# A four-layer graph network on one core: row loads of the third layer's scatter regrouped, and the geometry gather written straight to where it is kept

**Profiler page.** One profiled execution on the slowest core, in us unless ns is written; L12 is line 12 of the kernel. 1 busy time (PEld: TensorE's weight loads), 2 busy tenths in 40 slices (PEclk: granted clock), 3 DMA queues, 4 the chain that ended last, 5 costly groups with the idle time before them and its releaser, 6 DMA issues.

```text
span 2814.5 us, 35520 instructions
## 1 busy us (share of the span) xinstructions
PE 1677.6 (60%) x7305; PEld 1294.1 (46%) x7305; DVE 2096.1 (74%) x4139; ACT 518.5 (18%) x1857; POOL 2088.0 (74%) x2256
## 2 busy tenths in 40 slices
PE   0100110044435988589999996655379868777774
PEld 0000000044432655377777775444245558777673
DVE  8899878888886888699999997555653449666662
ACT  0100100233322222112222222000043331111111
POOL 7777777677776775688888882777777757777776
PEclk9999995555555565555555555555575659778886
DMA  2322222477751443111111111222122221000000
GB/s 51 61 46 60 62 58 32 116 159 149 163 121 35 97 92 90 37 24 28 28 28 28 28 28 23 38 39 39 31 38 47 48 45 21 17 17 19 19 19 12
DMA packets 409140, 147.28 MB, mean 52 GB/s; under 512 B 326774, under 2 KB 382985, under 8 KB 409064
## 3 DMA queue, kind: packets, MB, share of 16 engines
q1 hardware_dynamic: 326896, 67.79, 12.1%
q0 software_dynamic: 62720, 39.11, 9.1%
q10 hardware_dynamic: 19448, 39.59, 4.2%
HBM read 67.42 MB, written 66.20 MB: 47 GB/s over the span
## 4 chain that ended last, share of the span: by engine, by line
POOL 39%; issue 28%; DVE 16%; DMA 8%; PE 6%; DVEq 1%; POOLq 1%; ACT 1%; SPq 1%; ACTq 0%
POOL row L628 15%; POOL row L658 14%; POOL out L641 9%; DVE late L1848 5%; DVE msg L1858 3%; DMA row<-edge_x,win 3%; DMA row<-states,win 2%; PE bank L825 1%; DVE msg L1855 1%; PE bank L854 1%; PE bank L837 1%; PE bank L815 1%; PE bank L974 1%; DMA res_g<-idx_s 1%; DVE early L1752 1%
## 5 line engine op out<-in xcount | busy, mean ns | idle before, releaser
L628 POOL DMA_INDIRECT row<-states,win x784 | 747.8, 954 | 230.3 <-issue 216.9
L658 POOL DMA_INDIRECT row<-in_x,win x392 | 399.5, 1019 | 118.3 <-issue 117.4
L1752 DVE TENSOR_TENSOR_SCAN early<-flag,early,bank 32x512 f32<-32x512 f32 x192 | 242.0, 1260 | 149.3 <-DMA flag<-cont_d 75.3
L757 PE MATMUL bank<-ident,early 128*128 128x128 f32 x116 | 38.6, 445 | 389.6 <-DVEq L1516 329.1
L628 POOL DMA_INDIRECT row<-res_g,win x196 | 209.3, 1068 | 74.9 <-issue 53.3
L641 POOL DMA_INDIRECT out<-row,win_p x196 | 211.0, 1077 | 58.6 <-issue 54.2
L628 POOL DMA_INDIRECT row<-edge_x,win x196 | 209.4, 1068 | 58.5 <-issue 51.0
L641 POOL DMA_INDIRECT out<-early,win_p x196 | 194.9, 994 | 58.7 <-issue 57.3
L854 PE MATMUL bank<-centring,early 32*128 32x32 f32 x1176 | 232.5, 350 | 0.0
L854 PEld LDWEIGHTS bank<-centring,early 32*128 32x128 f32 x1176 | 220.8, 276 | 20.4 <-issue 18.6
L974 PE MATMUL bank<-late,zs 128*128 128x128 f32 x1568 | 217.3, 306 | 0.2
(11 more groups left out here) (372 smaller groups left out, 3881.3 us busy)
## 6 DMA issues: line engine op xcount, KB each, us to landing
flag<-cont_d SPq DMA_DIRECT2D x196, 64.0 KB
states<-early SPq DMA_DIRECT2D x49, 256.0 KB
row<-states,win POOLq DMA_INDIRECT x784
kept_g<-in_x ACTq DMA_DIRECT2D x39, 320.0 KB, 3.6
states<-kept_g ACTq DMA_DIRECT2D x39, 320.0 KB
out<-kept_g ACTq DMA_DIRECT2D x39, 320.0 KB
kept<-row SPq DMA_DIRECT2D x147, 64.0 KB
row<-in_x,win POOLq DMA_INDIRECT x392
```

The lines of the kernel that those rows point to most:

```text
L628: pool.indirect_dma_start(dest, None, tab, bass.IndirectOffsetOnAxis(win[:, turn, j, slot, c:c + 1], 0))\
L658: pool.indirect_dma_start(row[:, s, c, j * F:(j + 1) * F], None, x, bass.IndirectOffsetOnAxis(win[:, turn, j, s, c:c + 1], 0))\
L1752: v.tensor_tensor_scan(agg[:, s, :], flag[:, s, :], bank(s)[0:F, :], 0.0 if first else agg[:, (s - 1) % FEW, GE - 1:GE], ALU.mult, ALU.add)\
```

**Timings so far.**

| what | value |
|---|---|
| time, median of 3 (lowest to highest) | 2815.07 us (2809.38 to 2815.22) |
| the profiled execution's own time, and its span | 2816.72 us, 2814.5 us |
| mean granted TensorE clock | 0.653 |
| busy: PE, DVE, ACT, POOL | 1677.6, 2096.1, 518.5, 2088.0 us |
| chain that ended last: POOL, issue, DVE, DMA, PE | 39%, 28%, 16%, 8%, 6% |
| L628, geometry gathers `row<-res_g` x196 | 209.3 us busy, 1068 ns each, 74.9 us idle before |
| L641, scatters `out<-row` x196 | 211.0 us busy, 1077 ns each, 58.6 us idle before |

**Reference program.**

```python
x = _layernorm(x + _L0_gnn_ref(x, edge_index, ...))                           # attention over edges grouped by src
x = _layernorm(x + _L1_gnn_ref(x, edge_weight, edge_attr_3, edge_index, ...)) # radial and spherical coupling, summed by dst
x = _layernorm(x + _L2_gnn_ref(x, edge_index, ...))                           # attention over edges grouped by dst
x = _layernorm(x + _L3_gnn_ref(x, edge_attr_3, edge_index, ...))              # spherical harmonics, summed by dst
```

**Modification.** The geometry is no longer gathered into `row` and copied: GpSimd gathers each chunk straight into `kept_g`, in a loop written out in full, after it has waited for the base's stores, which read from the same memory. SyncE loses the 49 copies.

The rows to be scattered are loaded sixteen chunks (four groups) at a time, into one of three column ranges of `row` in turn, so that twelve groups have room. SyncE waits only for the scatters of three loads before. The flags and the results of that stage stand one step later in the program, and the stage on SyncE and on GpSimd is written out in full where it was a loop.

```diff
-            steps(sp, [(flags("l0", ...), 0),
-                       (keep("geo", lambda g: kept_g[:, chunks(g), :], lambda s: row[:, s, :, 0:GW]), 0), (results0, 9)])
+            steps(sp, [(flags("l0", ...), 0),
+                       (results0, 9)])
...
-            def put_rows(g, s, k):
-                sp.wait_ge(rows_out.sem(s), rows_out.after("l0", s, k)) if not (isinstance(k, int) and k == 0) else None
-                sp.dma_start(row[:, s, :, 0:F], by_src[:, chunks(g), 3 * F:4 * F]).then_inc(rows_kept.sem(s), 16)
-            steps(sp, [(put_rows, 0), (flags("l2", ...), 6), (results("l2", 1), 16)])
+            def put_rows(g, s, k, turn):
+                if s:
+                    return
+                for n in range(FEW):
+                    if k >= 3:
+                        sp.wait_ge(rows_moved.sem(n), rows_moved.after("l0", n, k - 2))
+                many, at = min(FEW, NG - g), k % 3 * F
+                sp.dma_start(row[:, 0:many, :, at:at + F],
+                             by_src[:, g * GC:(g + many) * GC, 3 * F:4 * F].rearrange("p (s c) f -> p s c f", c=GC))\
+                  .then_inc(rows_kept.sem(k % FEW), 16)
+            steps(sp, [(put_rows, 0), (in_turn(flags("l2", ...)), 7), (in_turn(results("l2", 1)), 17)],
+                  unroll=12 * UNROLL)
...
-            steps(pool, [(fetch("geo", [(res_g, edge_s[:, 1, :], 0)], []), 0)], unroll=2 * UNROLL, tail=2)
-            all_kept("geo")
             for b in range(2):
                 pool.wait_ge(S(f"base_out{b}"), 32 * BASE_USES[b])
             pool.wait_ge(S("short_out"), 32)
+            for g in range(NG):
+                s, k = g % FEW, g // FEW
+                if k:
+                    pool.wait_ge(rows_moved.sem(s), rows_moved.after("geo", s, k))
+                for c in range(g * GC, g * GC + GC):
+                    pool.indirect_dma_start(kept_g[:, c, :], None, res_g, bass.IndirectOffsetOnAxis(edge_s[:, 1, c:c + 1], 0))\
+                        .then_inc(rows_moved.sem(s), 16)
...
-            steps(pool, [(put("l0", put_a, lambda s, c: row[:, s, c, 0:F]), 0)], unroll=2 * UNROLL, tail=2)
+            steps(pool, [(put("l0", put_a, lambda s, c, turn: row[:, s, c, turn % 3 * F:turn % 3 * F + F]), 0)], unroll=12 * UNROLL)
```

More of the change, by code:

```diff
@@ L254, in build @@
         S = Sems(nc, ctx, "s")
-        rows_in = Slots(S, "rows_in", {"x0": (2 * GC, OC // GC), "l0": (GC, NG), "geo": (GC, NG), "l1": (2 * GC, NG),
+        rows_in = Slots(S, "rows_in", {"x0": (2 * GC, OC // GC), "l0": (GC, NG), "l1": (2 * GC, NG),
                                        "l2": (GC, NG), "l3": (GC, NG)})
-        rows_kept = Slots(S, "rows_kept", {"x0": (1, OC // GC), "l0": (3, NG), "geo": (1, NG), "l1": (1, NG), "l2": (1, NG),
-                                         "put": (1, NG)})
-        rows_out = Slots(S, "rows_out", {"l0": (GC, NG), "l3": (GC, NG)})
+        rows_kept = Slots(S, "rows_kept", {"x0": (1, OC // GC), "l0": (3, NG), "l1": (1, NG), "l2": (1, NG),
+                                         "put": (1, WINDOWS)})
+        rows_moved = Slots(S, "rows_moved", {"geo": (GC, NG), "l0": (GC, NG), "l3": (GC, NG)})
         rows_res = Slots(S, "rows_res", {"l0": (1, NG), "l1": (1, NG), "l2": (1, NG)})
@@ L549, in _ @@
                 sp.wait_ge(rows_kept.sem(s), rows_kept.end("l2", s))
-            def put_rows(g, s, k):
-                sp.wait_ge(rows_out.sem(s), rows_out.after("l0", s, k)) if not (isinstance(k, int) and k == 0) else None
-                sp.dma_start(row[:, s, :, 0:F], by_src[:, chunks(g), 3 * F:4 * F]).then_inc(rows_kept.sem(s), 16)
-            steps(sp, [(put_rows, 0), (flags("l2", flag_row(cont_d[1]), "l2_scanned"), 6), (results("l2", 1), 16)])
+            def put_rows(g, s, k, turn):
[8 more added lines that the diff above has]
+                  .then_inc(rows_kept.sem(k % FEW), 16)
+            in_turn = lambda stage: lambda g, s, k, turn: stage(g, s, k)
+            steps(sp, [(put_rows, 0), (in_turn(flags("l2", flag_row(cont_d[1]), "l2_scanned")), 7), (in_turn(results("l2", 1)), 17)],
+                  unroll=12 * UNROLL)
             release("l2", "l2_scanned")
@@ L591, in window_for @@
                     window(name, both[1 - turn], tables, g + 2, down)
-            phases = ("x0", "l0", "geo", "l1", "l2", "l3")
+            phases = ("x0", "l0", "l1", "l2", "l3")
             layers = ("l0", "l3")
@@ L619, in load @@
                         hold(S(name), g - FEW + 1)
-                    if tag in ("l0", "geo", "l1", "l2"):
+                    if tag in ("l0", "l1", "l2"):
                         hold(rows_kept.sem(s), rows_kept.after(tag, s, k))
@@ L635, in store @@
                     if tag == "l0":
-                        hold(rows_kept.sem(s), rows_kept.after("put", s, k + 1))
+                        hold(rows_kept.sem(k % FEW), rows_kept.after("put", k % FEW, k // FEW + 1))
                     else:
                         hold(S(f"{tag}_done"), g + 1)
-                    window_for("win_put", layers.index(tag), rows_out, tag, (win_p[:, 0].unsqueeze(1), win_p[:, 1].unsqueeze(1)), turn, [rows], g, s, k)
+                    window_for("win_put", layers.index(tag), rows_moved, tag, (win_p[:, 0].unsqueeze(1), win_p[:, 1].unsqueeze(1)), turn % 2, [rows], g, s, k)
                     for c in range(GC):
-                        pool.indirect_dma_start(out, bass.IndirectOffsetOnAxis(win_p[:, turn, s, c:c + 1], 0),
-                                                of(s, c), None, bounds_check=N - 1, oob_is_err=False).then_inc(rows_out.sem(s), 16)
+                        pool.indirect_dma_start(out, bass.IndirectOffsetOnAxis(win_p[:, turn % 2, s, c:c + 1], 0),
+                                                of(s, c, turn), None, bounds_check=N - 1, oob_is_err=False).then_inc(rows_moved.sem(s), 16)
                 return store
@@ L646, in settled @@
                 for s in range(FEW):
-                    pool.wait_ge(rows_out.sem(s), rows_out.end(tag, s))
+                    pool.wait_ge(rows_moved.sem(s), rows_moved.end(tag, s))
             pool.wait_ge(S("src_in"), 48)
@@ L706, in _ @@
             steps(pool, [(fetch("l3", [(states, get_3, 0)], ["l3_rowed"]), 0),
-                         (put("l3", put_o, lambda s, c: wide[:, s, c, 0:F]), 10)], unroll=2 * UNROLL, tail=2)
+                         (put("l3", put_o, lambda s, c, turn: wide[:, s, c, 0:F]), 10)], unroll=2 * UNROLL, tail=2)
             settled("l3")
@@ L1175, in f @@
                     if tag == "l3":
-                        act.wait_ge(rows_out.sem(s), rows_out.after(tag, s, k))
+                        act.wait_ge(rows_moved.sem(s), rows_moved.after(tag, s, k))
                     for c in range(GC):
@@ L1213, in _ @@
             for s in range(FEW):
-                act.wait_ge(rows_kept.sem(s), rows_kept.end("geo", s))
+                act.wait_ge(rows_moved.sem(s), rows_moved.end("geo", s))
             steps(act, [(weight_col, 0), (direct1, 1), (hidden1, 0), (scale_out("l1"), 7), (deviation("l1"), 6), (move_z("l1"), 5)])
@@ L1812, in _ @@
             for s in range(FEW):
-                dve.wait_ge(rows_kept.sem(s), rows_kept.end("geo", s))
+                dve.wait_ge(rows_moved.sem(s), rows_moved.end("geo", s))
             link(v.tensor_scalar(last_3, kept_g[:, :, AT_2], float(U_D), float(EP - 1), ALU.is_ge, ALU.mult))
```

**Forecast.** It took VectorE to bound the first layer's end and TensorE at a low clock the third layer: 2815 - 4 - 8 = 2803 us. The range was 2786 to 2817 us, 8 times in 10; faster by over 0.2% had 0.64.

**Effect.** Change in run time: -0.75%.

The changed kernel takes 2796.5 us (median of five, 2792.26 to 2799.88), the kernel before beside it 2813.8 us (median of five): 17.3 us less by the medians, a ratio of 0.9925 with a 95% interval of 0.9899 to 0.9951. The ratio stands for 21 us (14 to 28), so the size of the gain is known only to within several us. The profiled execution took 2792.26 us, with a span of 2790.0 us; that of before took 2816.72 us, so the two traces lie 24.5 us apart, more than the medians do.

What follows compares the result with a forecast made beforehand.

Steps and rivals of the forecast that it cites:

- step on the third layer: Third layer: looser flag loads let TensorE take over at its low clock, so the stage gains 8 us.
- Both terms: The predicted savings: 4 us at the first layer's end and 8 us in the third layer.
- GpSimd's gathers do not end the first layer: First layer: last geometry gather lands at 1108.7 us, last result is stored from 1134.6 us; earlier gathers alone bring nothing.
- The copies hold SyncE's stores, 4 us at the end of the layer: First layer: copies delay stores that free VectorE's buffer; without them about 4 us off the layer's end, no more.
- SyncE loads the flags behind rows that wait for scatters, and the new loads loosen that: Third layer: the scan waits 75.3 us for flags; the new loads loosen that by about four groups.
- The scatters end earlier: Third layer: with the new loads GpSimd's scatters end earlier; no separate size given.
- TensorE takes over at the low clock, so only 8 us are won: Third layer: at clock 0.50 a group takes 5.1 us, hiding most of the wait; 8 us taken from some 20 us.
- Steady matmuls keep the clock at 0.50 from the start, 2829 us: Third layer, strongest opposite case: 49 groups take 250 us, layer ends some 18 us later; chance of slower 0.12.
- The fourth layer moves with it: Fourth layer starts after the store of 2299.5 us and shifts with the third layer's end; no gain of its own.

**Why the prediction was right in its range and wrong in its step on the third layer.**

Forecast were 2803 us, 12 us off; measured were 2796.5 us, 17.3 us off, within the range. The direction was right. Both terms came out too small, 4 us for the first layer and 8 us for the third where 8 to 10 us and about 11 us were measured, and the second stood on a reason that the runs refute.

**The main cause.** Of the 17.3 us about half comes from each of two places where SyncE's in-order program made one engine's loads or stores wait for another's transfers. In the third layer SyncE loads the scan's flags behind a wait for GpSimd's scatters. Moving nothing but the flags in the kernel before, two steps later and two steps sooner, made the stretch from that layer's first scan to the fourth layer's first gather 251.0 and 232.1 us where it was 241.7 us; with the change it is 222.8 us. The times follow in order, less strongly: 2820.0 us with the flags later, 2811.8 us with them sooner (a difference of 3 us to the kernel before beside it, within what can't be told from none), 2801.07 us with the change's scatter part alone, against 2812 to 2815 us for the kernel before in those runs. In the first layer SyncE's stores stood behind the copies of the geometry, and each copy behind its gathers; with the direct gather alone the kernel took 2804.0 us against 2812.11 us. The ratios of the two parts alone, 0.9964 and 0.9961, multiply to 0.9925, that of the whole change.

**"GpSimd's gathers do not end the first layer."** Right. The last geometry gather started at 1106.1 us before and at 1106.5 us after, and the next layer still began 8.3 us sooner.

**"The copies hold SyncE's stores, 4 us at the end of the layer."** The mechanism was right, the size was not: that part alone is worth 8 us by the medians and 10 us by the ratio. Only the tail behind the last gather had been counted. The stores stood behind copies earlier too: before, SyncE waited 51.4 us for the gathers that its copies needed, and VectorE waited 6.7 us in five places for a buffer to be stored, 4.2 us of it ahead of the last gather; after the change neither wait is left. In the traces of four kernels with the direct gather the stretch from the first layer's first scan to the second layer's first gather is 243.2 to 249.3 us, in four without it 256.9 to 261.3 us.

**"SyncE loads the flags behind rows that wait for scatters, and the new loads loosen that."** Right, as the two runs with moved flags show. Making the changed kernel wait one load sooner, so that only two loads of rows fit, lengthened the third layer's stretch from 222.8 to 235.2 us and left the time at 2799.68 us: a part of the gain, by the times not clear of noise.

**"The scatters end earlier."** They did not: the last one started 219.8 us after the third layer's first scan before and 219.5 us after it with the change. It was the scans that caught up with them.

**"TensorE takes over at the low clock, so only 8 us are won."** This step failed. The trace of before showed TensorE busy for 19.59 of 20 us at a clock of 0.50, and 5.1 us a group was taken for what the stage needs. The same trace spoke against it: there the chain that ended last runs along GpSimd's scatters from 2018.7 to 2254.4 us, then through a landing scatter and a load of flags, and along TensorE only from 2262.3 us. With half of the scatters left out TensorE was busy for 20.00 of 20 us from 2080 to 2180 us at a clock of 1.00, a group took 2.76 us, the third layer's stretch shrank to 155.0 us and the kernel to 2721.53 us. What took over after the change was not TensorE but the scatters: ScalarE's last result starts at 2259.1 us, the last scatter at 2272.8 us, the fourth layer's first gather at 2276.1 us. The bound that the sum needed was GpSimd's end of about 2281 us in the trace before, against the 2299.5 us at which the layer's last store began: some 18 us of room. The stretch became 18.9 us shorter in the trace, and that part alone is worth 11 us in time. That the 8 us lie near these 11 us is luck, since they were drawn from a clock that did not set the stage's end.

**"Steady matmuls keep the clock at 0.50 from the start, 2829 us."** It did not come so: in the changed kernel the clock read 0.94 to 1.00 from 2060 to 2120 us while TensorE was busy without a gap, so less idle time did not bring a lower clock there.

**"The fourth layer moves with it."** Right: from its first gather to the end it took 511.7 us before and 513.9 us after.

**What to carry to other kernels.**

When one queue issues work for several consumers, list for each of its waits what stands behind it: a load that a scan needs can be held by a scatter that it has nothing to do with, and moving it a few steps can shorten the stage with no engine doing less work (here from 241.7 to 232.1 us, though the kernel's time by only 3 us). Less work on the engine that ends the stage is worth more: with half of the scatters left out the kernel took 75 us less. Before taking a slow clock as a stage's limit, ask whether it came behind waits; and after loosening a wait, take the next bound from the other engine's own end in the same trace, here the last scatter, 18 us before the last store.

**What the runs showed of the hardware.**

In the third layer TensorE's low clock came behind waits. After the change the granted clock was 1.00 (2.4 GHz) while TensorE was busy for 20.00 of 20 us. At 2120 us TensorE stood still for 9.1 us, because VectorE waited for flags, and in that stretch, busy for 10.87 us, the clock read 0.59: the eight small matmuls of a group took 1.07 us together ahead of the pause and 1.91 us in the two groups behind it. With half of the scatters left out the clock held 1.00 from 2080 to 2180 us. The Trainium skill, "TensorE: Matmul & The Clock Gate", section "HAM oscillation — how this bites in real kernels", describes loops whose compute is shorter than the wait for their data, so that the clock falls again each round. This stage's trace agrees in part: the clock fell behind the wait of 9.1 us, but from 2120 to 2260 us, where it read 0.50 to 0.84, TensorE was not held all of the time. A stretch of full busy time does not alone give the high clock: TensorE was busy for 20.00 of 20 us at 0.50 (1.2 GHz) in the kernel after from 2200 to 2220 us, and in the first layer of the kernel before from 1040 to 1080 us. Why the clock stayed low there isn't shown.

The direct geometry gathers began later than those through a slot, at 836.1 us in place of 820.6 us, because GpSimd now waits for the base's stores, 17.0 us at once; they ended within 0.4 us of the old ones, and no loss from it is seen in the trace.
